# Five mixes of a time-mix layer: bias on ScalarE, product and additions on VectorE

## The diff under test

ScalarE copies each product out of its bank, with the bias added, into `xf` (four pieces of 128 x 128). VectorE then multiplies `xf` by `sx` in one instruction of 128 x 512 and adds `xa` in a second one; the projections wait for VectorE. The last residual addition moves to VectorE too. GpSimd keeps its other work, in the same order. A bank of a mix is free when ScalarE has read it. The places of the five mixes in VectorE's order stay; in ScalarE's order the five copies are new.

```diff
 # GpSimd
-            def mid_add(n, m, p, i):
-                f, b = ORDER[i], i % 3
-                eng.wait_ge(dve_mid.sem, dve_mid.count(f"m{f}", n))
-                po.tensor_tensor(xf[:, b, :, :], xf[:, b, :, :], xa[:, :, 1:P + 1],
-                                 ALU.add).then_inc(pool_mid.sem, 1)
-            def fin_out(n, m, p):
-                eng.wait_ge(dve_fin.sem, dve_fin.count("y", n))
-                po.tensor_tensor(rr[:, :], rr[:, :], x1[:, :], ALU.add).then_inc(pool_fin.sem, 1)
 # VectorE, mid_mix
-                eng.wait_ge(pe_mid.sem, pe_mid.count(f"M{f}", n))
-                eng.wait_ge(pe_mid.sem, pe_mid.count(last_use, n if i >= 3 else n - 1))
-                for c in range(C):
-                    last = ve_.scalar_tensor_tensor(xf[:, b, c, :], ps[:, c * P:(c + 1) * P],
-                                                    col("maa_stack", c, MIX.index(f)), sx[:, c, :], ALU.add, ALU.mult)
-                last.then_inc(dve_mid.sem, 1)
+                eng.wait_ge(act_mix.sem, act_mix.count(f"b{f}", n))
+                ve_.tensor_tensor(xf[:, b, :, :], xf[:, b, :, :], sx[:, :, :], ALU.mult).then_inc(dve_mid.sem, 1)
+                eng.wait_ge(dve_mid.sem, dve_mid.count(f"m{f}", n))
+                ve_.tensor_tensor(xf[:, b, :, :], xf[:, b, :, :], xa[:, :, 1:P + 1],
+                                  ALU.add).then_inc(dve_mid.sem, 1)
 # VectorE, fin_y
                 ve_.tensor_tensor(rr[:, :], bank_of("FV")[:, :], rr[:, :], ALU.mult).then_inc(dve_fin.sem, 1)
+                eng.wait_ge(dve_fin.sem, dve_fin.count("y", n))
+                ve_.tensor_tensor(rr[:, :], rr[:, :], x1[:, :], ALU.add).then_inc(dve_fin.sem, 1)
 # ScalarE
+            def mid_bias(n, m, p, f):
+                b = ORDER.index(f) % 3
+                last_use = {"v": "Rp", "w": "G", "k": "Kp", "r": "Vp", "g": "D1"}[f]
+                eng.wait_ge(pe_mid.sem, pe_mid.count(f"M{f}", n))
+                eng.wait_ge(pe_mid.sem, pe_mid.count(last_use, n if f in "rg" else n - 1))
+                for c in range(C):
+                    last = sc.activation(xf[:, b, c, :], bank_of(f"M{f}")[:, c * P:(c + 1) * P], ACT.Identity,
+                                         bias=col("maa_stack", c, MIX.index(f)))
+                last.then_inc(act_mix.sem, 1)
 # ScalarE, step
                 if m: mid_tx(*m)
+                if m: mid_bias(*m, "v")
                 if a: att_exp(*a, 0)
+                if m: mid_bias(*m, "w")
                 if a: att_exp(*a, 1)
...
                 if a: att_exp(*a, 2)
+                if m: mid_bias(*m, "k")
                 if t: tail_oT(*t)
...
                 if m: mid_k(*m)
+                if m: mid_bias(*m, "r")
                 if m: mid_ez(*m)
                 for c in range(C):
                     if a: att_probT(*a, c)
                 if t: tail_xhat(*t)
+                if m: mid_bias(*m, "g")
                 if m: mid_r(*m)
```

More of the change, by code:

```diff
@@ L224, in build @@
         dve_att = Steps(sem("dve_att"), "stats aggr nm mx0 mx1 ri0 ri1 mx2 mx3 ri2 ri3 xin xst xag nm1")
-        dve_mid = Steps(sem("dve_mid"), "sx xx mv mw mk mr mg g s0m s0c")
+        dve_mid = Steps(sem("dve_mid"), "sx xx mv fv mw fw mk fk mr fr mg fg g s0m s0c")
         dve_wkv = Steps(sem("dve_wkv"), units("a s q"))
         dve_tail = Steps(sem("dve_tail"), "o1 var o3 og x1 st ag nm sx2 xk2 xr2")
-        dve_fin = Steps(sem("dve_fin"), "y")
+        dve_fin = Steps(sem("dve_fin"), "y out")
         act_att = Steps(sem("act_att"), "xn yn Mn Mm v p0 p1 n0 n1 p2 p3 n2 n3 T0 T1 T2 T3 xhat")
         act_mid = Steps(sem("act_mid"), "xa tx vT dt k ez r th")
+        act_mix = Steps(sem("act_mix"), "bv bw bk br bg")
         act_decay = Steps(sem("act_decay"), "w0 w1 w2 w3")
@@ L234, in build @@
         pool_att = Steps(sem("pool_att"), "ve rs ve1 rs1")
-        pool_mid = Steps(sem("pool_mid"), "xa0 fv fw fk fr fg")
+        pool_mid = Steps(sem("pool_mid"), "xa0")
         pool_wkv = Steps(sem("pool_wkv"), "z0 z1 rk z2 z3 z4 z5 z6 z7")
         pool_tail = Steps(sem("pool_tail"), "hve hrs ve rs xc20")
-        pool_fin = Steps(sem("pool_fin"), "out")
         pe_att = Steps(sem("pe_att"), "Mn Mm V S0 S1 S2 S3 T0 T1 T2 T3 O")
@@ L252, in build @@
         reader.update({f"T{i}": (act_att, f"T{i}") for i in range(C)})
-        reader.update({f"M{f}": (dve_mid, f"m{f}") for f in MIX})
+        reader.update({f"M{f}": (act_mix, f"b{f}") for f in MIX})
         def ring_of(job):
@@ L424, in mid_xa0 @@
                 v0 = held(eng, regs[0], 16 * (m + 1))
-                v1 = held(eng, regs[1], dve_mid.count("xx", n - 1))
-                v2 = held(eng, regs[2], pool_mid.count("fg", n - 1))
+                v1 = held(eng, regs[1], dve_mid.count("fg", n - 1))
                 eng.wait_ge(pool_const, CONSTS)
@@ L429, in mid_xa0 @@
                 eng.wait_ge(dve_mid.sem, v1)
-                eng.wait_ge(pool_mid.sem, v2)
                 po.tensor_copy(xa[:, :, 0], st1[:, p, :]).then_inc(pool_mid.sem, 1)
-            def mid_add(n, m, p, i):
-                f, b = ORDER[i], i % 3
-                eng.wait_ge(dve_mid.sem, dve_mid.count(f"m{f}", n))
-                po.tensor_tensor(xf[:, b, :, :], xf[:, b, :, :], xa[:, :, 1:P + 1],
-                                 ALU.add).then_inc(pool_mid.sem, 1)
             def wkv_rk(n, m, p):
@@ L476, in step @@
                 if t: tail_hrs(*t)
-                if m: mid_add(*m, 0)
                 if w: wkv_s0(*w, 4)
-                if m: mid_add(*m, 1)
-                if f: fin_out(*f)
-                if m: mid_add(*m, 2)
                 if w: wkv_s0(*w, 5)
-                if m: mid_add(*m, 3)
                 if w: wkv_s0(*w, 6)
@@ L486, in step @@
                 if t: tail_xc20(*t)
-                if m: mid_add(*m, 4)
                 if w: wkv_s0(*w, 7)
@@ L571, in mid_mix @@
                 f, b = ORDER[i], i % 3
-                last_use = {"v": "Rp", "w": "G", "k": "Kp", "r": "Vp", "g": "D1"}[f]
-                eng.wait_ge(pe_mid.sem, pe_mid.count(f"M{f}", n))
-                eng.wait_ge(pe_mid.sem, pe_mid.count(last_use, n if i >= 3 else n - 1))
-                ps = bank_of(f"M{f}")
-                for c in range(C):
-                    last = ve_.scalar_tensor_tensor(xf[:, b, c, :], ps[:, c * P:(c + 1) * P],
-                                                    col("maa_stack", c, MIX.index(f)), sx[:, c, :], ALU.add, ALU.mult)
-                last.then_inc(dve_mid.sem, 1)
+                eng.wait_ge(act_mix.sem, act_mix.count(f"b{f}", n))
[3 more added lines that the diff above has]
+                                  ALU.add).then_inc(dve_mid.sem, 1)
             def mid_gate(n, m, p):
@@ L654, in tail_x1 @@
                 eng.wait_ge(xres_copied[p], 16 * (m + 1))
-                eng.wait_ge(pool_fin.sem, pool_fin.count("out", n - 1))
+                eng.wait_ge(dve_fin.sem, dve_fin.count("out", n - 1))
                 ve_.tensor_tensor(x1[:, :], bank_of("Wo")[:, :], xres[:, p, :], ALU.add).then_inc(dve_tail.sem, 1)
@@ L800, in mid_xa @@
                 eng.wait_ge(pe_mid.sem, pe_mid.count("Tx", n))
-                eng.wait_ge(dve_mid.sem, dve_mid.count("xx", n - 1))
-                eng.wait_ge(pool_mid.sem, pool_mid.count("fg", n - 1))
+                eng.wait_ge(dve_mid.sem, dve_mid.count("fg", n - 1))
                 for c in range(C):
@@ L903, in fin_store @@
             def fin_store(n, m, p):
-                eng.wait_ge(pool_fin.sem, pool_fin.count("out", n))
+                eng.wait_ge(dve_fin.sem, dve_fin.count("out", n))
                 dst = out[n] if isinstance(n, int) else out[bass.ds(n, 1)].rearrange("o p f -> (o p) f")
@@ L1049, in mid_P @@
                     eng.wait_ge(wv_centred, 2)
-                eng.wait_ge(pool_mid.sem, pool_mid.count(f"f{f}", n))
+                eng.wait_ge(dve_mid.sem, dve_mid.count(f"f{f}", n))
                 eng.wait_ge(*bank_free(job, n))
@@ L1054, in mid_D1 @@
             def mid_D1(n, m, p):
-                eng.wait_ge(pool_mid.sem, pool_mid.count("fw", n))
+                eng.wait_ge(dve_mid.sem, dve_mid.count("fw", n))
                 eng.wait_ge(*bank_free("D1", n))
```

## The program it belongs to

```python
x = attention(x, ctx)                                  # scores, softmax, projection, + x
xa = ln(x) * ln1_w + ln1_b
sx = shifted(xa) - xa
xxx = tanh((xa + sx * maa_x) @ maa_w1)                 # 5 x 32 values a token
xxx = einsum('blfd,fde->blfe', xxx, maa_w2)
xm = xa[:, :, None] + sx[:, :, None] * (maa_stack + xxx)
xk, xw, xv, xr, xg = (xm[:, :, j] for j in range(5))   # the five mixes
w = exp(-exp(time_decay + tanh(xw @ td_w1) @ td_w2))
r, k, v, g = xr @ Wr.T, xk @ Wk.T, xv @ Wv.T, silu(xg @ Wg.T)
out = scan(r, k, v, w, u, s0)                          # s = k v + w s
x1 = x + groupnorm(out) * g @ Wo.T
kk = square(relu(xk2 @ Wfk.T)); rr = sigmoid(xr2 @ Wfr.T)
return x1 + rr * (kk @ Wfv.T)
```

## Baseline

| | before |
|---|---|
| median of three runs | 2410.0 us (2405.19 to 2412.07) |
| the profiled execution's own time | 2429.17 us |
| its span in the trace | 2426.9 us |
| TensorE matmul busy | 2036.6 us (84%) |
| VectorE busy | 2022.7 us (83%) |
| GpSimd busy | 1022.2 us (42%) |
| ScalarE busy | 905.3 us (37%) |

### One profiled run, no edit

One profiled execution on the slowest core, in us unless ns is written; L12 is line 12 of the kernel. 1 busy time (PEld: TensorE's weight loads), 2 busy tenths in 40 slices (PEclk: granted clock), 3 DMA queues, 4 the chain that ended last, 5 costly groups with the idle time before them and its releaser, 6 DMA issues. The chain is left out here.

```text
span 2426.9 us, 39722 instructions
## 1 busy us (share of the span) xinstructions
PE 2036.6 (84%) x12548; PEld 1410.7 (58%) x12548; DVE 2022.7 (83%) x2788; ACT 905.3 (37%) x1793; POOL 1022.2 (42%) x818
## 2 busy tenths in 40 slices
PE   6879888988889888889888888888898888898755
PEld 3656666665656555566555666555666555666533
DVE  3698888988888888889888989888888888889872
ACT  3334343333343333433333434333433333433211
POOL 1355344543344434354444344434344444445531
PEclk9889999999899999999999999999999999999877
DMA  5232223222222222222222222222222222222220
GB/s 194 76 87 75 84 75 84 75 78 70 81 76 78 80 72 75 79 79 74 80 75 72 81 83 75 78 77 70 81 83 74 72 79 71 79 76 77 74 65 9
DMA packets 86163, 189.51 MB, mean 78 GB/s; under 512 B 18800, under 2 KB 35312, under 8 KB 84944
## 3 DMA queue, kind: packets, MB, share of 16 engines
q1 hardware_dynamic: 64464, 170.19, 24.6%
q10 hardware_dynamic: 21504, 16.78, 2.2%
HBM read 161.78 MB, written 16.78 MB: 74 GB/s over the span
## 5 line engine op out<-in xcount | busy, mean ns | idle before, releaser
L612 DVE TENSOR_TENSOR_SCAN S<-wrep,S 128x1024 f32<-128x1024 f32 x256 | 620.9, 2425 | 16.2 <-DVE S L603 10.9
L437 POOL TENSOR_TENSOR xf<-xf,xa 128x512 f32<-128x512 f32 x160 | 318.1, 1988 | 310.6 <-DVE xf L577 310.5
L621 DVE TENSOR_TENSOR S<-S,rT 128x1024 f32<-128x1024 f32 x256 | 391.2, 1528 | 4.1
L453 POOL COPY S<-s 128x8 f32<-128x8 f32 x256 | 217.8, 851 | 389.7 <-PE bank L1078 356.1
L603 DVE TENSOR_TENSOR S<-vrep,kT 128x1016 f32<-128x1016 f32 x256 | 341.9, 1335 | 39.6 <-issue 35.2
L407 POOL TENSOR_SCALAR rstd<-mv 128x1 f32<-128x1 f32 (+1 forms) x96 | 108.5, 1130 | 530.3 <-DVE mv L541 309.5
L1078 PE MATMUL bank<-S,slide 128*32 128x256 f32 x2048 | 175.3, 416 | 159.5 <-DVE S L621 159.5
L577 DVE SCALAR_TENSOR_TENSOR xf<-bank,par,sx 128x128 f32<-128x128 f32 x640 | 179.2, 342 | 77.6 <-PE bank L1038 75.0
L964 PE MATMUL bank<-xf,Wk 128*128 128x128 f32 x1024 | 140.0, 302 | 71.6 <-ACT prob L785 68.2
L1078 PEld LDWEIGHTS bank<-S,slide 128*32 128x32 f32 x2048 | 41.4, 110 | 253.0 <-issue 149.2
L964 PEld LDWEIGHTS bank<-xf,Wk 128*128 128x128 f32 x1024 | 134.1, 215 | 79.2 <-ACT prob L785 68.5
(11 more groups left out here) (124 smaller groups left out, 3649.8 us busy)
## 6 DMA issues: line engine op xcount, KB each, us to landing
vrep<-v_dram SPq DMA_DIRECT2D x256, 512.0 KB
xc<-x_c SPq DMA_DIRECT2D x32, 256.0 KB, 2.7
xs<-x_s SPq DMA_DIRECT2D x32, 256.0 KB, 3.0
xres<-xin SPq DMA_DIRECT2D x32, 256.0 KB, 2.4
v_dram<-vT ACTq DMA_DIRECT2D x32, 256.0 KB, 2.4
out<-rr ACTq DMA_DIRECT2D x32, 256.0 KB, 2.5
Wv<-big_w SPq DMA_DIRECT2D x1, 1024.0 KB, 8.1
Wk<-big_w SPq DMA_DIRECT2D x1, 1024.0 KB, 10.0
```

What stands on the lines that cost most here:

```text
L437: po.tensor_tensor(xf[:, b, :, :], xf[:, b, :, :], xa[:, :, 1:P + 1], ALU.add).then_inc(pool_mid.sem, 1)
L453: po.tensor_copy(S[:, u % 2, :, 0], s0[:, p, k:k + UJ]).then_inc(pool_wkv.sem, 1)
L612: ve_.tensor_tensor_scan(s, wrep[:, u % C, :, :].rearrange("p j t -> p (j t)"), s, 0.0, ALU.mult, ALU.add).then_inc(dve_wkv.sem, 1)
L621: ve_.tensor_tensor(s, s, rT[:, p, u % C, :].unsqueeze(1).broadcast_to([P, UJ, P]), ALU.mult).then_inc(dve_wkv.sem, 1)
```

## A guess before measuring

The prediction took VectorE, busy 83% of the span, to bound the kernel. Added work 2.9 plus waits 4.4 less relief 4 made 3.3 us a step, 105 us over about 32 steps: 2510 us, 2440 to 2560 us 8 times in 10.

## Timing with the edit

The edit cost 5.4% of the run time.

The changed kernel took 2545.82 us in the median of four runs (2538.53 to 2552.31), the kernel before 2411.03 us beside it: ratio 1.0539, 95% interval 1.0505 to 1.0572, so 135 us slower. The span of the profiled execution grew from 2426.9 to 2536.5 us.

A forecast was written before the change was run, and what follows sets the result against it.

The forecast's parts named there:

- The relief of the recurrence, 4 us a step: VectorE's recurrence: six GpSimd passes of 128x512 a step removed give back 4.8 us at most, taken as 4 us.
- VectorE's added work, 2.9 us a step: VectorE: five mixes, each 0.4 us longer as two instructions than as four pieces, and the residual addition: about 2.9 us.
- The gap of 0.15 us: Between a mix's two VectorE instructions of about 0.68 us each: a dependence of some 0.15 us.
- The waits, 4.4 us a step: VectorE waiting for ScalarE's copies: 1.2 us longer each for v and r, 2 us for g, none for w and k.
- For g the step: g's copy stands behind the tail's normalisation on ScalarE, 0.81 + 1.14 us, so VectorE waits 2 us.
- For r the forecast: Ahead of r's mix VectorE already stands waiting for the product, so the copy makes it wait some 1.2 us longer.
- The sum, 3.3 us a step: Whole step: 2.9 us work plus 4.4 us waits less 4 us relief; 105 us over about 32 steps.
- The rival that was named: Waits fall into VectorE's idle time, relief is 4.8 us: 1.9 us a step gained, about 2350 us; faster by over 0.3%: 0.12.

## Looking back

### Why the prediction was right in its direction and size, and where its steps were off

The kernel took 2545.82 us; 2510 us were forecast, with 2440 to 2560 us as the range. The main cause of the loss is that VectorE, whose order is fixed, stands waiting for ScalarE's copy ahead of three of the five mixes of a step: its idle time ahead of the mixes rose from 77.6 to 230.2 us. With the same work on the same engines, and only those three mixes taken later by VectorE, 42.3 us of it were left, and the kernel took 0.9848 of the time before in place of 1.0539. The same later places in the kernel without copies gained nothing that can be told from none (0.9956, interval 0.9897 to 1.0014). With only g's copy put ahead of the normalisation on ScalarE, the idle time fell by 55.9 us and the kernel took 46 us less.

**The relief of the recurrence, 4 us a step: right.** It was forecast from GpSimd's passes running into VectorE's multiplications. Scan, outer product and multiplication became 127.7 us shorter, 4.0 us in each of 32 steps. In the step of the trace before, a GpSimd addition that takes 1.18 us where nothing holds it up began beside a scan:

```profile
1258.32 1.18 POOL L437 TENSOR_TENSOR xf<-xf,xa 128x512 f32<-128x512 f32 x1 [0.23 <-DVE xf L577]
...
1276.44 2.28 DVE L612 TENSOR_TENSOR_SCAN S<-wrep,S 128x1024 f32<-128x1024 f32 x1
1276.61 3.09 POOL L437 TENSOR_TENSOR xf<-xf,xa 128x512 f32<-128x512 f32 x1 [5.96 <-DVE xf L577]
1278.76 2.02 DVE L621 TENSOR_TENSOR S<-S,rT 128x1024 f32<-128x1024 f32 x1
```

It ended at 1279.70 us, 0.98 us after the scan, and the multiplication behind it ended at 1280.78 us, 1.08 us after the addition, though it took 2.02 us and had begun at 1278.76 us. The two took turns rather than sharing. The Trainium skill, "SBUF — State Buffer", section "SBUF: two separate sides", describes this as an exclusive lock on a port pair that VectorE's instructions with two SBUF inputs and GpSimd both need; these ends agree with it to within 0.2 us, at 1.18 us for the addition and 1.22 us for the multiplication by themselves. Some of the relief came back at another place: the subtraction that makes `sx` took 38.1 us in place of 27.2 us, as one of GpSimd's remaining products, at 1225.41 us of the trace after, ran beside it (1.77 us, against 0.68 us in the next step) and not beside a multiplication.

**VectorE's added work, 2.9 us a step: mis-sized, 2.2 us measured.** The two instructions of a mix came to 110.7 + 109.9 us against 179.2 us for the four pieces, 1.3 us a step, and the residual to 0.7 us. The gap of 0.15 us assumed between the two dependent instructions was 0.03 us (5.5 us of idle time before 160 additions), 0.2 us a step.

**The waits, 4.4 us a step: the sum nearly right at 4.8 us, the shares not.** (230.2 - 77.6) / 32 is 4.8. The waits in the timelines of the two traces, added up over all 32 steps, give the shares:

| wait ahead of the mix | before, us (steps with a wait) | after, us (steps with a wait) | growth forecast, us a step | growth measured, us a step |
|---|---|---|---|---|
| v | 38.6 (29) | 65.7 (32) | 1.2 | 0.8 |
| r | 31.3 (20) | 101.6 (32) | 1.2 | 2.2 |
| g | 2.9 (1) | 59.9 (31) | 2 | 1.8 |

For g the step was right in mechanism and size. For r the forecast took VectorE to be waiting for the product in every step, and added the copy's 1.14 us to that wait. It had waited in 20 steps only, and in the changed kernel the product itself comes later against VectorE. In one step of the trace after, VectorE began r's multiplication at 1264.98 us after a wait of 3.10 us, so it had come to the mix at 1261.88 us; ScalarE could begin the copy only 1.92 us later, at 1263.80 us. Before, VectorE's mean wait for this product had been 0.98 us.

The forecast had no term for what VectorE's wait at v does to TensorE. The second maximum of the softmax stands behind v's mix on VectorE, ScalarE's second exponential waits for that maximum, and TensorE's last score product for the exponential. TensorE stood 2.20 us there in that step, 1.14 us in a step of the trace before. While it stood, its granted clock fell to 0.50, the 1.2 GHz level, and the projection for v, 3.74 us at a clock of 1.00 in the trace before, took 5.46 us:

```profile
1245.62 2.08 PE L992 MATMUL bank<-probT 128*128 128x512 f32 x2 [2.20 <-ACT prob L765]
...
1250.54 5.46 PE L959 MATMUL bank<-xf,Wv 128*128 128x128 f32 x32
```

```profile
1244.00:1254.00 10.00, 8.38 (x31) 6.65 (x32) 9.90 (x15) 5.21 (x14) 2.20 (x2) 0.50 0.20 53
```

The second fence is TensorE's, VectorE's and the other engines' busy time from 1244 to 1254 us, with the granted clock third from the end. ScalarE's copy of that projection waited longer for it, before (first line) and after:

```profile
ACT vT L817 <- PE bank L964: 26.4, 11, 4.2
```

```profile
ACT vT L807 <- PE bank L959: 90.5, 32, 4.8
```

This copy stands in ScalarE's queue ahead of the last exponential, and the exponential frees the bank that the next projection needs, behind which r's product comes. With the maximum taken ahead of v's mix, in the run with three mixes later, that copy waited 9.6 us, and the clock was 1.00 from 1240 to 1270 us. As three mixes were moved at once there, the share of this one move was not measured.

**The sum, 3.3 us a step: 3.0 us from the terms as measured** (2.2 + 4.8 - 4.0), 95 us of the 109.6 us between the two spans. That it came so close is in part luck: the work was put 0.7 us too high and the waits 0.4 us too low. Of the rest, the longer subtraction for `sx` makes 10.9 us and the reciprocals of the softmax 3.2 us; VectorE's smaller waits nearly cancel (the reciprocals idled 26 us more, the first product of the tail 11 us more, the maxima 33 us less). The measured 135 us between the medians is larger than the difference of the profiled spans, because the profiled execution before took 2429.17 us against a median of 2411.03 us, and that of the changed kernel, 2538.53 us, was the quickest of its four.

**The rival that was named,** waits falling into idle time that was there anyway, did not come about: moving the bias alone to ScalarE, with VectorE's work cut and none added, cost 105 us (ratio 1.0436, with 220.5 us of waits for copies).

**TensorE's clock** fell from 0.925 to 0.894 on average, and the same 12548 matmuls kept TensorE busy for 2113.1 us in place of 2036.6; the prediction had no term for it. It is not the whole cause: with the first exponential ahead of v's copy the mean clock was 0.907 and nothing was gained, and with g's copy ahead 46 us were gained at 0.895. With the mixes later it was 0.927 again, so a part of what that run gained may have come by the clock; no run changed the clock alone, and its share of the 135 us is not measured.

The Trainium skill, "Perfetto Trace Analysis", section "Optimizing Scalar/DVE Operations", says that moving work from a saturated VectorE to ScalarE may make sense. Here VectorE was busy 83% of the span, and the bias moved by itself cost 4.4%; the whole change paid, at a ratio of 0.9848, once VectorE had other work to do during the copies.

### What to carry to other kernels

When a pass that reads a bank on an in-order engine is split, with the first half on another engine, look at what the in-order engine did just before that pass: if it stood waiting for the product already, up to the new copy's whole duration is added there. Look also at what stands behind that pass in its order: here a maximum on which TensorE's next product hung came later too. Move the consumer down the order by at least the copy's duration in the same change, behind work that is ready. And put the copy ahead of anything on the copying engine that itself waits for the engine of the consumer.

### What the runs showed of the hardware that was not expected

Two dependent VectorE instructions of 128 x 512, with a semaphore wait between them, started 0.03 us after the end of the first, as a mean of 160 mixes; 0.15 us had been assumed. The gap is not the same for every pair: in the same trace the first of the four 128 x 128 pieces that read the shifted sequence of the tail stage starts 0.20 us after the instruction that makes it (1284.55 to 1284.75 us).

Taking six 128 x 512 additions a step off GpSimd and giving them to VectorE, with nothing else changed, made VectorE's busy time grow by 15.9 us only (2022.7 to 2038.6 us), though the five mix additions alone are 110.8 us: the collisions with GpSimd had cost the recurrence 114.7 us (1354.0 to 1239.3 us over scan, outer product and multiplication). The kernel still took 49 us longer, as VectorE also idled 33.0 us more.
